# Projections: GpSimd rotates the queries behind its root chain, VectorE multiplies queries and keys, then rotates the keys

**Profiler page.** The page is one execution under the profiler, slowest core; times in us unless marked ns, Lnnn a source line. Parts: engine busy times, 40 slices in busy tenths (PEclk is TensorE's granted clock), DMA queues, the critical chain, the costliest instruction groups (busy, mean ns, idle before and its releaser), DMA issues. The chain is left out here.

```text
span 1441.4 us, 31004 instructions
## 1 busy us (share of the span) xinstructions
PE 1269.2 (88%) x11206; PEld 638.9 (44%) x11206; DVE 1204.6 (84%) x2268; ACT 1044.0 (72%) x1372; POOL 357.1 (25%) x586
## 2 busy tenths in 40 slices
PE   4776999999999999999999978999497766799987
PEld 2444433343333434333333325766343334478754
DVE  6895899998998989989999736999669989655668
ACT  3553399889999999999999967665277655366642
POOL 3220112121122211220210124223000377200575
PEclk9988599999999999999999989999798879899999
DMA  6887232330414224032330046874561255866776
GB/s 203 272 258 228 58 71 48 46 84 6 105 29 83 52 32 99 6 86 48 83 84 2 5 95 198 250 252 135 197 207 48 82 185 185 263 227 206 226 232 193
DMA packets 159208, 186.40 MB, mean 129 GB/s; under 512 B 18900, under 2 KB 135380, under 8 KB 158036
## 3 DMA queue, kind: packets, MB, share of 16 engines
q1 hardware_dynamic: 136056, 151.45, 37.6%
q0 software_dynamic: 6144, 16.79, 3.8%
q10 hardware_dynamic: 16864, 16.26, 3.2%
HBM read 100.81 MB, written 83.36 MB: 128 GB/s over the span
## 5 line engine op out<-in xcount | busy, mean ns | idle before, releaser
L1378 ACT ACTIVATE att_prob<-att_score,late_score_scale 128x1024 f32<-128x1024 f32 (+3 forms) x640 | 587.3, 991 | 54.6 <-PE att_score L1498 48.9
L1347 DVE TENSOR_REDUCE att_m_part<-att_mx 128x1 f32<-128x512 f32 (+3 forms) x928 | 542.7, 646 | 50.4 <-PE att_mx L1438 23.2
L1478 PE MATMUL att_pv<-att_prob,early_v 128*32 128x256 f32 (+3 forms) x4096 | 321.3, 402 | 0.8 <-POOL att_prob L1304 0.6
L1432 PE MATMUL att_mx<-early_kop,early_qop 48*128 48x512 f16 (+3 forms) x1168 | 296.2, 356 | 8.8 <-DVE att_neg_m L1317 6.5
L1498 PE MATMUL att_score<-early_qop,early_kop 50*128 50x512 f16 (+3 forms) x1280 | 257.8, 353 | 4.9 <-ACT att_prob L1378 1.8
L1304 POOL TENSOR_SCALAR_AFFINE_SELECT att_prob<-att_prob 128x256 f32<-128x256 f32 x256 | 103.3, 408 | 572.8 <-ACT att_prob L1378 569.4
L1432 PEld LDWEIGHTS att_mx<-early_kop,early_qop 48*128 48x128 f16 x1168 | 90.1, 95 | 150.5 <-DVE att_m_part L1347 92.0
L1478 PEld LDWEIGHTS att_pv<-att_prob,early_v 128*32 128x32 f32 x4096 | 90.4, 108 | 123.3 <-issue 85.8
L2301 PE MATMUL rwkv_prod<-rwkv_xm,late_mixT 128*128 128x512 f32 x192 | 99.4, 670 | 37.0 <-ACT rwkv_kvr L2255 27.6
L1498 PEld LDWEIGHTS att_score<-early_qop,early_kop 50*128 50x128 f16 x1280 | 71.1, 93 | 117.2 <-ACT att_prob L1378 86.0
L2050 POOL DMA_INDIRECT rows<-rwkv_xs,routing_slot_i x64 | 68.5, 1070 | 111.6 <-DVE routing_slot_i L2142 92.4
(11 more groups left out here) (272 smaller groups left out, 1908.4 us busy)
## 6 DMA issues: line engine op xcount, KB each, us to landing
va<-qkv_v SPq DMA_DIRECT2D x8, 1024.0 KB, 6.4
early_v<-va SPq DMA_DIRECT2D x8, 1024.0 KB, 5.2
moe_xt<-rows SPq DMA_DIRECT2D x30, 256.0 KB, 3.4
rows<-att_zeros SPq DMA_DIRECT2D x8, 928.0 KB, 6.5
early_kop<-qk SPq DMA_DIRECT2D x48, 128.0 KB, 4.6
routing_xp<-parts SPq DMA_DIRECT2D x24, 256.0 KB, 3.8
results<-moe_y ACTq DMA_DIRECT2D x24, 256.0 KB, 2.8
results<-blend_x ACTq DMA_DIRECT2D x22, 256.0 KB, 2.9
```

What stands on the lines that cost most here:

```text
L1347: nc.vector.tensor_reduce(cells[:, sides[0]:sides[-1] + 1, some], mx[:, banks[0]:banks[-1] + 1, 0:len(hps) * w].rearrange("p a (h w) -> p ...
L1378: nc.scalar.activation(prob[:, r % (PROBS * HP), :, n0:], score[:, at % 2, :, n0:], ACT.Exp, scale=late_weights.score_scale[:, 0:1])\
L1432: op = nc.tensor.matmul(bank[:, n * w:(n + 1) * w], qop[rows, slot, t, hp, i * P:(i + 1) * P], kop[rows, slot, hp, c * GT:c * GT + w], sta ...
L1478: op = nc.tensor.matmul(pv[at, cols], v[:, slot, j, at], prob[:, (st * HP + h // 2) % (PROBS * HP), h % 2, cols], start=(j == 0), stop=(j ...
```

**Starting point.**

- time, median of 3: 1445.24 us (1440.89 to 1445.24)
- the profiled execution: 1443.14 us, span 1441.4 us
- busy over the span: PE, DVE, ACT, POOL: 88%, 84%, 72%, 25%
- 60 to 75 us (steady projections): PE, DVE, ACT, POOL busy: 11.64, 14.47, 7.03, 2.90 us of 15
- 105 to 120 us (last projections): the same: 14.69, 12.14, 5.78, 0.00 us of 15
- DMA share, 75 to 90 us: 0.90

**Reference program.**

```python
xn = _layernorm(x, axis=-1)             # x: 2 x 2048 x 256
qkv = xn @ w_qkv                        # 256 x 768
q, k, v = jnp.split(qkv, 3, axis=-1)
def _apply_rope(x, cos, sin):           # for q and for k
    x_even = x[..., ::2]
    x_odd = x[..., 1::2]
    rot_even = x_even * cos - x_odd * sin
    rot_odd = x_odd * cos + x_even * sin
    ...
```

**Modification.** GpSimd, which ran only the root chain, now also rotates the queries of block m-2 behind the root of block m. VectorE multiplies queries, then keys, and rotates only the keys. The counter of finished rotations becomes one semaphore for queries and one for keys, and VectorE and ScalarE wait for the one they need. The instructions of the rotation are the same.

```diff
--- before.py
+++ after.py
@@ -763,8 +763,9 @@
         v_done = s.step("v_done", credit=2)
         v_copied = s.step("v_copied", credit=1)
         passed = s.sem("passed")
+        pool_past = s.sem("pool_past")
         turns_done = s.step("turns_done", credit=2 * QK)
-        rot_done = s.step("rot_done", credit=QK)
+        rot_done = [s.sem(f"rot_done{p}") for p in range(QK)]
         hi_done = s.step("hi_done")
         parts_done = s.step("parts_done", credit=QK)
         xn_stored = [s.sem(f"xn_stored{p}") for p in range(2)]
@@ -849,14 +850,24 @@
             nc.gpsimd.memset(v[:, :, :, :, :, D:], 1.0).then_inc(set_done, 1)
             ln.read.open(pool)
 
-            for n in range(G):
-                ln.root(nc, pool, n, n % 2)
+            def rotated(n, p):
+                if n > 0:
+                    pool.wait_ge(parts_done.sem, parts_done.done((n - 1) * QK + p))
+                pool.wait_ge(turns_done.sem, turns_done.done(n * QK + p))
+                pool.sem_inc(pool_past, 1)
+                nc.gpsimd.tensor_tensor(rot[:, p, 0], by_cos[:, p, 0], by_sin[:, p, 1], ALU.subtract)
+                nc.gpsimd.tensor_tensor(rot[:, p, 1], by_cos[:, p, 1], by_sin[:, p, 0], ALU.add).then_inc(rot_done[p], 1)
+
+            for m in range(G + 2):
+                if m < G:
+                    ln.root(nc, pool, m, m % 2)
+                if m >= 2:
+                    rotated(m - 2, 0)
 
         @block.vector
         def _(dve):
             ln.lo_done.open(dve)
             turns_done.open(dve)
-            rot_done.open(dve)
             parts_done.open(dve)
 
             def weights():
@@ -878,7 +889,8 @@
                 c = n * QK + p
                 if p == 0:
                     dve.wait_ge(rope_in[b], q * 32 + 32)
-                dve.wait_ge(rot_done.sem, rot_done.freed(c, QK))
+                if n > 0:
+                    dve.wait_ge(rot_done[p], n)
                 dve.wait_ge(qk_done.sem, qk_done.done(c))
                 for dst, table in ((by_cos, cos), (by_sin, sin)):
                     op = nc.vector.tensor_tensor(dst[:, p], qk_ps[:, p],
@@ -890,7 +902,7 @@
                 dve.wait_ge(parts_done.sem, parts_done.freed(c, QK))
                 dve.wait_ge(turns_done.sem, turns_done.done(c))
                 nc.vector.tensor_tensor(rot[:, p, 0], by_cos[:, p, 0], by_sin[:, p, 1], ALU.subtract)
-                nc.vector.tensor_tensor(rot[:, p, 1], by_cos[:, p, 1], by_sin[:, p, 0], ALU.add).then_inc(rot_done.sem, 1)
+                nc.vector.tensor_tensor(rot[:, p, 1], by_cos[:, p, 1], by_sin[:, p, 0], ALU.add).then_inc(rot_done[p], 1)
 
             def last(n, b, q, p):
                 c = n * QK + p
@@ -910,7 +922,8 @@
                 for p in range(QK):
                     if mid:
                         products(*mid, p)
-                        rotated(*mid, p)
+                if mid:
+                    rotated(*mid, 1)
                 if new and early:
                     low(*new)
                 for p in range(QK):
@@ -945,7 +958,7 @@
                 ln.scaled(nc, act, n, b, xin[:, b])
 
             def first_part(n, b, q, p):
-                act.wait_ge(rot_done.sem, rot_done.done(n * QK + p))
+                act.wait_ge(rot_done[p], n + 1)
                 act.wait_ge(qk_stored[b], (q + 1) * (16 * QK * KC))
                 nc.scalar.copy(parts[p][:, b, :, 0], rot[:, p]).then_inc(hi_done.sem, 1)
```

**After the run.** Slower: a run takes 0.58% more time than it did.

The changed kernel takes 1453.34 us (median of 10 runs, 1451.3 to 1457.58) against 1445.24 us; the ratio is 1.0058, 95% interval 1.0042 to 1.0074. It is slower by 0.58%, some 8 us. The profiled execution has a span of 1453.7 us.

What follows compares the result with a forecast made beforehand. The prediction took VectorE to bound the projection steps before, and a 15.8 us loop against 13.7 after: +12 us in six steps, less a little in the last two, net about +11 on 1445; 1456 us, range 1446 to 1466.

Steps and rivals of the forecast that it cites:

- VectorE bounds the steps before the change, and losing 1.4 us of rotation there gives 11 us at best: Projection steps: a steady step takes 13.7 us, nearly all VectorE work; eight steps lose one 1.4 us rotation each.
- The loop, forecast at 15.8 us: Projection steps: root, GpSimd's query rotation, ScalarE's casts and scaled rows, last subtraction, moments, next root; 15.8 us against 13.7.
- About 2 us more in each of six steps, 12 us: Projection steps that have a root: the closed loop makes each about 2 us longer, +12 us in all.
- If the rotations hinder each other, another 0.5 to 1 us a step: Rotations on GpSimd and VectorE: if they slow one another, a step takes 0.5 to 1 us more.
- The last two steps give 0.5 to 1 us each back: Last two projection steps, without root or scaled rows: may win 0.5 to 1 us each, partly bound by TensorE and stores.
- The way to the other side, 1437 us, if GpSimd rotated nearly as fast as VectorE right behind the query products: Projection steps: root already ended, loop under VectorE's shorter step, some 1.2 us saved a step; faster given 0.08.

**Why the prediction was right.**

It forecast 1456 us, slower, because a loop through three engines would close; measured were 1453.34 us, and the cause is that loop. (The seed is the first guess of the reciprocal root; a step is counted from one seed to the next.) The main cause, shown: with the query rotation behind the root on GpSimd, the query cast starts 4.7 us behind the end of the query products (76.92 to 81.57 us) instead of 1.4 (87.40 to 88.83); scaled rows, key cast, last subtraction, moments and next root follow it in their engines' order, and a step takes 15.1 to 15.6 us instead of 13.1 to 13.7 (one step apart, told below). In the trace VectorE waits 8.4 us in five steps for the key cast, where it waited for none before. With ScalarE scaling the rows ahead of the query cast, which takes their 2.07 us out of that chain, the changed kernel took 1446.17 us; with one Newton step fewer in the root, 1.2 us less, it took 1444.97 us. The kernel before took 1446.65 and 1445.23 us with the same two edits, against 1445.24 without. The start of the cast in the kernel before is read from these lines:

```profile
86.18 1.22 DVE L884 TENSOR_TENSOR qkv_by_sin<-qkv_qk_ps,qkv_sin 128x1024 f32<-128x1024 f32 x1
87.50 0.69 DVE L892 TENSOR_TENSOR qkv_rot<-qkv_by_cos,qkv_by_sin 128x512 f32<-128x512 f32 x1
...
88.83 1.05 ACT L950 CAST feed_xp<-qkv_rot 128x1024 f16<-128x1024 f32 x1 [2.87 <-DVE qkv_rot L893]
```

Step by step:

- *VectorE bounds the steps before the change, and losing 1.4 us of rotation there gives 11 us at best.* The bound was read rightly: VectorE was busy for 14.47 of 15 us in the steady projections before. The 11 us never showed, since VectorE is not the bound any more. It was busy for 12.0 to 12.1 of 15 us between 75 and 105 us and waited for the rest. Even with the loop shortened to 13.8 us by moving the scaled rows, the time was only that of before. The 13.7 us of a steady step were read from the longest of the clean ones; two others took 13.09.
- *The loop, forecast at 15.8 us.* Its terms, forecast and measured in the step from 73.3 to 88.9 us: root 4.8 and 4.8; rotations 2.6 and 2.9 (1.27, and 1.71 with 0.44 of waiting in it); casts 1.04 and 1.03 each; scaled rows 2.07 and 2.07; last subtraction 1.22 and 1.23; from there to the end of the next seed 2.6 and 2.2; handovers 0.4 and 0.2. The sum was 15.55, 0.2 less than forecast. One reading in it was wrong without harm: the rotation of VectorE that stretched the root chain in the kernel before was that of the queries (87.50 to 88.80 us, beside GpSimd's instruction of 0.66 us from 87.59), not that of the keys; it left VectorE with the change, so the root did take 4.8 us.
- *About 2 us more in each of six steps, 12 us.* The count was the term that was mis-sized, and the growth of a full step was set a little low, as its base was 13.7 and not 13.1 us; the two errors partly cancel. The first of the six gained nothing: its moments wait for the load of the rows in both kernels (VectorE's `qkv_ln_stats` follows 1.85 us idle on the load before, 1.34 after), and the fourth root's seed (VectorE's `qkv_ln_guess`) stands at 41.5 us in both. Another, between the fifth and sixth seeds, grew by only 0.5 us, from 15.73 to 16.23: ScalarE's two sign copies (3.8 us, once) held VectorE for 2.6 us in it in both kernels, so the root had ended (62.06) before the query products did (63.32) and was not in the chain. The other four grew by 2.4, 2.5, 1.4 and about 2.4 us. Together that is 9.2 us instead of 12.
- *If the rotations hinder each other, another 0.5 to 1 us a step.* They do, one instruction at a time, but it costs almost nothing: with one more wait, so that VectorE starts its rotation only when GpSimd's is done, the kernel took 1454.19 us, the same within the measurement. VectorE's stretched rotation ends before the key cast could start; only GpSimd's 0.44 us, in three steps, lie in the chain.
- *The last two steps give 0.5 to 1 us each back.* They gave 0.6 us together (9.2 us late at the last low part, 8.6 at attention's load).
- *The way to the other side, 1437 us, if GpSimd rotated nearly as fast as VectorE right behind the query products.* GpSimd needs 1.27 us for an instruction of 0.69 and in four of six steps waits for its root first. A slow GpSimd is not needed for the loss: with both rotations on VectorE, but behind the products of queries and keys, the kernel took 1457.37 us. A faster GpSimd was not tried. By the lengths above it would take 2 x 0.58 = 1.2 us out of the chain, an estimate, as much as the shorter root did; that gave the loss back (1444.97 us) and no gain, so nothing here points to 1437 us.

The factor between the two engines agrees with the Trainium skill, "GPSIMD Engine Reference", section "Elementwise — side-by-side cycle accounting": there a two-input addition of 2048 float32 elements takes 1.96 times as long on GpSimd as on VectorE; here it is 1.27 against 0.69 us, 1.84 times, for 512.

**What to carry to other kernels.**

Work that leaves the busiest engine can give nothing when its result comes back to that engine through others that run strictly in order: follow the result until it closes on the next step, add the terms, and compare that sum with the busy time of the engine. Then count the steps in which the loop can act at all; a step already held by a load or by another engine's one-time work takes up much of the delay. Where such a loop is too long, an instruction that merely stands in it by order (here 2.07 us of scaled rows between two casts) can be moved out without changing any result; here that gave the loss back, but no gain over the kernel before.

**What the runs showed of the hardware.**

When GpSimd and VectorE both combined two operands from SBUF (the on-chip memory), their instructions took turns. In the step from 73.3 to 88.9 us of the changed kernel, VectorE's first key rotation ran from 79.68; GpSimd's second instruction, begun at 79.83, took 1.71 instead of 1.27 us; VectorE's second, begun at 80.34, took 1.74 instead of 0.69 and ended at 82.08, 0.54 us behind GpSimd's end at 81.54. In the next step VectorE's first key rotation (95.98, 1.20 us long) likewise ended 0.54 us behind GpSimd's second instruction (at 96.64). VectorE's products, which read one operand from PSUM, ran at 1.22 us beside GpSimd's rotation and stretched nothing. With the two kept apart all instructions were back at 1.27 and 0.69 us. These lengths fit turns of one instruction each, and that agrees with the Trainium skill, "SBUF — State Buffer", section "Who interferes with whom": a VectorE instruction with two SBUF inputs contends with a GpSimd instruction that reads SBUF. By section "SBUF: two separate sides" of the same page of the Trainium skill, whichever of the two starts first has the shared port pair for the whole instruction. VectorE's products have one input in PSUM, and by the section "Who interferes with whom" an instruction with at most one SBUF input does not contend; this trace agrees (1.22 us).
